# Self attention of a decoder layer in nine pieces on a table of steps, the value table built by copies, and the expert bias loaded elsewhere

**Profiler page.** One profiled execution on the slowest core, in us unless ns is written; L12 is line 12 of the kernel. 1 busy time (PEld: TensorE's weight loads), 2 busy tenths in 40 slices (PEclk: granted clock), 3 DMA queues, 4 the chain that ended last, 5 costly groups with the idle time before them and its releaser, 6 DMA issues.

```text
span 653.9 us, 10401 instructions
## 1 busy us (share of the span) xinstructions
PE 533.4 (82%) x3193; PEld 447.0 (68%) x3193; DVE 406.4 (62%) x1209; ACT 235.5 (36%) x780; POOL 240.1 (37%) x333
## 2 busy tenths in 40 slices
PE   1992795889689967998415999999999999999990
PEld 1581353656476546777305999999999999999980
DVE  3258139545945396497821367876777777777764
ACT  1100343354324432665102443344334434443430
POOL 4103010101010011020441266766766666666654
PEclk9956899899969996999756999999999999999995
DMA  7001993100000000000144666655665666566420
GB/s 224 0 1 24 352 367 126 41 8 6 12 1 9 8 10 8 9 24 16 36 153 179 190 200 205 227 205 181 217 229 193 203 214 229 199 216 228 161 58 17
DMA packets 41220, 81.47 MB, mean 125 GB/s; under 512 B 8118, under 2 KB 32704, under 8 KB 36046
## 3 DMA queue, kind: packets, MB, share of 16 engines
q1 hardware_dynamic: 35550, 67.99, 30.9%
q0 software_dynamic: 5616, 12.82, 6.5%
HBM read 66.17 MB, written 17.63 MB: 128 GB/s over the span
## 4 chain that ended last, share of the span: by engine, by line
PE 63%; DVE 19%; ACT 3%; issue 3%; DMA 2%; POOL 1%; POOLq 0%; SPq 0%; ACTq 0%; DVEq 0%
PE psum_a L1482 11%; PE psum_b L1482 10%; PE psum_c L1494 10%; PE psum_v L1494 10%; PE psum_b L1246 6%; PE psum_v L1351 3%; DVE front_then_w_ring L862 3%; PE psum_a L1320 3%; ACT work L672 2%; DMA front_weights_then_tail<-in_b 2%; PE psum_b L1253 1%; DVE score_max L952 1%; PE psum_m L1468 1%; PE psum_m L1366 1%; DVE front_then_w_ring L872 1%
## 5 line engine op out<-in xcount | busy, mean ns | idle before, releaser
L1482 PE MATMUL psum_a<-front_then_w_ring 128*128 128x128 f32 x640 | 77.4, 281 | 11.7 <-ACT front_then_w_ring L749 11.7
L1482 PEld LDWEIGHTS psum_a<-front_then_w_ring 128*128 128x128 f32 x640 | 77.2, 198 | 13.1 <-issue 12.1
L672 ACT ACTIVATE work<-psum_a,score_max 128x77 f32<-128x77 f32 x256 | 62.7, 340 | 51.0 <-DVE score_max L952 50.9
L760 ACT ACTIVATE front_then_w_ring<-psum_a,front_then_w_ring 128x128 f32<-128x128 f32 x160 | 45.7, 369 | 81.6 <-PE psum_a L1482 81.6
L1482 PEld LDWEIGHTS psum_b<-front_then_w_ring 128*128 128x128 f32 x608 | 70.8, 192 | 2.5 <-issue 1.6
L1494 PE MATMUL psum_v<-expert_w,front_then_w_ring 128*128 x320 | 72.4, 379 | 0.0
L1482 PE MATMUL psum_b<-front_then_w_ring 128*128 128x128 f32 x608 | 71.0, 275 | 1.4 <-ACT front_then_w_ring L749 1.4
L760 ACT ACTIVATE front_then_w_ring<-psum_b,front_then_w_ring 128x128 f32<-128x128 f32 x152 | 43.5, 368 | 72.4 <-PE psum_b L1482 72.4
L1246 PE MATMUL psum_b<-front_then_w_ring,front_weights_then_tail 128*128 128x512 f32 x128 | 65.6, 656 | 4.3 <-ACT front_then_w_ring L640 1.7
L1494 PE MATMUL psum_c<-expert_w,front_then_w_ring 128*128 x304 | 68.8, 379 | 0.0
L952 DVE TENSOR_REDUCE score_max<-psum_a 128x4 f32<-128x308 f32 x64 | 30.1, 471 | 60.7 <-PE psum_a L1323 60.4
(11 more groups left out here) (204 smaller groups left out, 890.7 us busy)
## 6 DMA issues: line engine op xcount, KB each, us to landing
front_then_w_ring<-in_w1b SPq DMA_DIRECT2D x39, 1028.0 KB
expert_w<-in_w SPq DMA_DIRECT2D x8, 1024.0 KB, 11.8
weighed_outputs<-routing SPq DMA_DIRECT2D x1, 4992.0 KB, 21.0
weighed_outputs<-work SPq DMA_DIRECT2D x39, 128.0 KB, 1.8
token_rows<-front_then_w_ring SPq DMA_DIRECT2D x16, 128.0 KB, 1.7
front_then_w_ring<-in_x SPq DMA_DIRECT2D x2, 512.0 KB, 7.1
second_buffers<-in_x SPq DMA_DIRECT2D x2, 512.0 KB, 5.6
front_weights_then_tail<-in_b SPq DMA_DIRECT2D x1, 1024.0 KB, 10.1
```

What stands on the lines that cost most here:

```text
L672: last = act.activation(prob[:, u % RING_U, at_k:at_k + SC], pa[:, H % 2, g * SC:(g + 1) * SC], ACT.Exp, bias=smax[:, j % 2, head:head + 1])
L760: last = act.activation(hidT[t % 2][:, c, :], src[:, n, q * P:(q + 1) * P], ACT.Gelu, bias=bias[:, c:c + 1])
L1482: last = pe.matmul(dst[:, n, q * P:(q + 1) * P], w1[:, k, c * P:(c + 1) * P], xtT[t % 2][:, k, :], start=(k == 0), stop=(k == KD - 1))
```

**Old kernel.**

| what | value |
|---|---|
| time, median of 3 runs (lowest, highest) | 649.7 us (648.65, 656.25) |
| the profiled execution: its own time, its span | 655.73 us, 653.9 us |
| mean granted TensorE clock | 0.907 |
| busy over the span | PE 82%, DVE 62%, ACT 36%, POOL 37% |
| 30 to 40 us: PE busy, instructions, clock | 10.00 us, 53, 0.54 |
| 40 to 50 us: PE busy, instructions, clock | 9.99 us, 32, 0.61 |
| 73 to 141 us (first chunk of steps): PE, DVE busy, clock | 52.30, 38.19 us, 0.95 |
| 141 to 205 us: PE, DVE busy, clock | 51.73, 38.49 us, 0.89 |
| 205 to 266 us: PE, DVE busy, clock | 49.17, 37.36 us, 0.89 |
| 266 to 320 us (no self attention left): PE, DVE busy, clock | 46.28, 39.99 us, 0.98 |
| 320 to 338 us (routing): PE busy, clock | 3.31 us, 0.50 |
| 338 to 360 us: PE busy, clock | 9.13 us, 0.61 |
| 360 to 650 us (experts): PE busy, clock | 276.34 us, 0.98 |

**Reference program.**

```python
# 1. additive "self attention" (a running sum along the sequence)
h = layernorm(x) * gamma + beta
keys, values = h @ Wk.T + bk, h @ Wv.T + bv
kw = exp((keys @ Wka.T + bka) / sqrt(256));  kw = kw / cumsum(kw, axis=1)
x1 = layernorm(x + cumsum(kw * keys, axis=1) * values)
# 2. cross attention, 16 heads of 16, on 77 context rows with a mask
x2 = layernorm(x1 + softmax(mask(Q(x1) @ K(ctx).T / 4)) @ V(ctx) @ Wo.T)
# 3. mixture of 8 experts, the best 2 of each token, gelu
out = layernorm(x2 + sum_e weight_e * (gelu(x2 @ w1[e].T + b1[e]) @ w2[e].T + b2[e]))
```

**Change tried.**

- Self attention works in nine pieces: tiles 0, 1, and 2 to 3 of chunk 0, then two tiles at a time. A table says at which of the 64 steps each stage of each piece stands. Pieces 0 and 1 are done in the prologue, pieces 2 and 3 there up to their exponentials. Each intermediate has two buffers of two tiles instead of one of four.
- The input is loaded by piece, ahead of the weights; each weight has its own semaphore; the constants are loaded from ScalarE's queue.
- The value table: one projection for each sequence into 77 rows (4 matmuls of 256 columns), an eviction, and 12 DMAs that copy the heads' rows to their places, in place of 48 matmuls with 32 columns and DVE copies. The key table's products go from DVE to GpSimd, each sequence's for itself; the two memsets ahead of it go from GpSimd to DVE.
- The input's normalisation goes from DVE to ScalarE, the product with the weights' reciprocals from DVE to GpSimd. LayerNorm's moments use `bn_aggr` in place of six small operations.
- `r2` and `x2c` have two places instead of four.
- `b2`, `lnw`, `lnb` (the experts' output bias and the last norm's constants) are loaded while cross attention runs, after tile 9's store, and not after the second expert tile's `w1`; ScalarE waits for `b2` at its first use and not ahead of the first expert tile.

```diff
+PIECES = ((0, 0, 1), (0, 1, 2), (0, 2, 4)) + tuple((n, j, j + 2) for n in range(1, CHUNKS) for j in (0, 2))
+AHEAD_OF_SCORES = {"moments": 23, "normalise": 21, "turn": 17, "keys": 16, "key_weights": 15, "sum": 12, "invert0": 11,
+                   "invert1": 10, "values": 10, "pool": 9, "times": 8, "attention": 8, "add": 6, "x1": 5, "x1_turn": 5, "queries": 4}
+FIRST_STEPS = {
+    2: {"invert0": 0, "invert1": 1, "pool": 2, "times": 2, "attention": 2, "add": 3, "x1": 4, "x1_turn": 4, "queries": 5},
+    3: {"sum": 5, "invert0": 6, "invert1": 7, "values": 5, "pool": 8, "times": 9, "attention": 9, "add": 11, "x1": 12, "x1_turn": 12,
+        "queries": 13}, ...
+def step_of(stage, p):
+    if p in FIRST_STEPS:
+        return FIRST_STEPS[p].get(stage)
+    return (p - 1) * 2 * QUADS - 2 - AHEAD_OF_SCORES[stage]
...
 sync:
-            load_chunk(0)
-            (gamma, beta, bk, bka, bv); wk, wka, wv -> weights_in
-            sp.wait_ge(made, MADE)
-            ctxT, mask, wxk, wxv, wq, wo, rw, rb -> ctx_in; load_chunk(1)
+            load_x(0); wka; load_x(1); ctxT, wxk, wxv -> ctx_in; load_x(2); wv; load_x(3)
+            mask -> ctx_in; wq; load_x(4); wo, rw, rb -> late_in
+            sp.wait_ge(zeroed, 2)
+            sp.wait_ge(v_evicted, 1)
+            for c in range(BLOCKS):
+                for h in BLOCK_HEADS[c]:
...
+                        sp.dma_start(vblk[at_row:at_row + k1 - k0, :, :, c, h * VW:h * VW + DK], v_rows[k0:k1, :, :, h, :]).then_inc(v_in, 16)
...
+                if t == 9:
+                    sp.wait_ge(qT_ready, NP)
+                    sp.dma_start(lnb_s, lnb.partition_broadcast(P)).then_inc(ln_in, 16)
+                    sp.dma_start(lnw_s, lnw.partition_broadcast(P)).then_inc(ln_in, 16)
+                    sp.dma_start(LATE[:, 0:E * D], b2.rearrange("e d -> (e d)").partition_broadcast(P)).then_inc(b2_in, 16)
...
                 load_w1(t)
-                if t == 1:
-                    sp.wait_ge(lg_ready, TILES)
-                    (the same three loads)
 gpsimd:
+            def weigh_keys(p, part):
...
+                pool.tensor_tensor(kw(p)[:, ks], kw(p)[:, ks], kexp(p)[:, ks], ALU.mult).then_inc(kw_ready, 1)
+            def keys_table(b):
...
+                    last = pool.tensor_tensor(kbd[:, b, c], heads, hmask..., ALU.mult)
+            for p in range(4):
+                input_rsqrt(p)
+            block_owners()
+            keys_table(0)
+            values_times_keys(0); weigh_keys(0, 0); values_times_keys(1); weigh_keys(1, 0); rsqrt(LN2, 0)
...
 scalar:
+            def input_normalise(p):
...
+                    last = act.activation(h0(p)[:, j, :], x_of(p)[:, j, :], ACT.Identity, scale=rstd, bias=shift)
...
             def weighed_bias(t):
+                if t == 0:
+                    act.wait_ge(b2_in, 16)
...
             act.preload_act_table(ACT.Gelu)
-            act.wait_ge(b2_in, 16)
             act.wait_ge(map_ready, MAPS)
             turned_rows(0)
 tensor:
+            def context_values():
                 for b in range(B):
-                    for (c, h), at_v in V_OF.items():
-                        shift = P + c * P - h * SC
-                        for k in range(KD):
-                            last = pe.matmul(pc[:, b, at_v:at_v + 2 * DK]..., ctx_s[:, k, b, shift:shift + P], wxv_s[:, k, :]...[:, :, h, :], ...)
+                    for k in range(KD):
+                        last = pe.matmul(pc[0:SC, 0, b * D:(b + 1) * D], ctx_s[:, k, b, :], wxv_s[:, k, :], ...)
...
-            normalised(0); keys(0); key_weights(0); context(); values(0, 0); values(0, 1)
-            turn_attention(0); x1_features(0); queries(0); scores(0); scores(1)
+            normalised(0); keys(0); context_keys(); key_weights(0); context_values(); normalised(1); keys(1)
+            values(0); key_weights(1); values(1); normalised(2); keys(2); key_weights(2); turn_attention(0)
+            normalised(3); keys(3); key_weights(3); x1_features(0); turn_attention(1); queries(0)
+            scores(0); scores(1); x1_features(1); queries(1); values(2)
+            for H in range(CHUNKS * STEPS):
+                attention_step(H)
```

More of the change, by code:

```diff
@@ new lines, in _ @@
+            load_weights(wq_s, wq, wq_in)
+            load_x(4)
+            load_weights(wo_s, wo, late_in)
+            load_weights(rw_s, rw, late_in)
+            sp.dma_start(rb_s, rb.partition_broadcast(P)).then_inc(late_in, 16)
+            sp.wait_ge(zeroed, 2)
+            sp.wait_ge(v_evicted, 1)
+            for c in range(BLOCKS):
+                for h in BLOCK_HEADS[c]:
+                    k0, k1 = max(c * P - h * SC, 0), min((c + 1) * P - h * SC, SC)
+                    at_row = h * SC + k0 - c * P
+                    with nc.allow_non_contiguous_dma(reason="16 values of a head and key"):
+                        sp.dma_start(vblk[at_row:at_row + k1 - k0, :, :, c, h * VW:h * VW + DK], v_rows[k0:k1, :, :, h, :]).then_inc(v_in, 16)
@@ L550, in rows_of_choice @@
                 pool.tensor_scalar(ext[:, ts, :, 2], higher[:, ts], float(NOWHERE), None, ALU.add).then_inc(ext_ready, 1)
[L552 to L556, removed]
+            for H in range(CHUNKS * STEPS):
+                if H % QUADS == 1 and H >= 9:
+                    x2_invert((H - 9) // QUADS)
+                if piece_at("sum", H) is not None:
+                    values_times_keys(piece_at("sum", H))
+                if piece_at("invert0", H) is not None:
+                    weigh_keys(piece_at("invert0", H), 0)
+                if piece_at("invert1", H) is not None:
+                    weigh_keys(piece_at("invert1", H), 1)
+                if piece_at("add", H) is not None:
+                    rsqrt(LN2, piece_at("add", H))
+                if piece_at("moments", H) is not None:
+                    input_rsqrt(piece_at("moments", H))
+                if H == RANKS_STEP + 1:
+                    rows_of_choice(0)
             x2_invert(14)
@@ L603, in _ @@
             pool.wait_ge(table_ready, 1)
-            for j in range(CT):
-                pool.wait_ge(x2_out[j], CHUNKS * 16)
+            for j in range(2):
+                pool.wait_ge(x2_out[j], TILES // 2 * 16)
             pool.wait_ge(ext_out, len(SETS) * 16)
@@ L632, in _ @@
         def _(act):
+            for dst, src in ((gam, gamma), (bet, beta)):
+                with nc.allow_non_contiguous_dma(reason="256 values, one per partition"):
+                    act.dma_start(dst[:, :], src.rearrange("(k p) -> p k", p=P)).then_inc(consts_in, 16)
+            act.dma_start(wk_s, wk.rearrange("(k p) n -> p k n", p=P)).then_inc(wk_in, 16)
+            for dst, src in ((bk_s, bk), (bka_s, bka), (bv_s, bv)):
+                with nc.allow_non_contiguous_dma(reason="256 values, one per partition"):
+                    act.dma_start(dst[:, :], src.rearrange("(k p) -> p k", p=P)).then_inc(consts_in, 16)
             act.wait_ge(consts_in, 5 * 16)
@@ L635, in _ @@
             act.wait_ge(bka_ready, 1)
-            def normalised(n):
-                act.wait_ge(hT_mm, n + 1)
+            def input_normalise(p):
+                act.wait_ge(LN1["rstd_ready"], p + 1)
+                if p >= 2:
+                    act.wait_ge(hT_mm, p - 1)
+                for j in range(tiles_of(p)):
+                    last = act.activation(h0(p)[:, j, :], x_of(p)[:, j, :], ACT.Identity, scale=LN1["rstd"][:, p % 2, j:j + 1],
+                                          bias=LN1["shift"][:, p % 2, j:j + 1])
+                last.then_inc(h0_ready, 1)
@@ new lines, in attention_step @@
+            def attention_step(H):
+                exponentials(H)
+                if H >= 1:
+                    turned_probs(H - 1)
+                if H % QUADS == 3 and H >= 7:
+                    turned_heads((H - 7) // QUADS)
+                if H % QUADS == 1 and H >= 13:
+                    output_features((H - 13) // QUADS)
+                if piece_at("key_weights", H - 1) is not None:
+                    key_weights(piece_at("key_weights", H - 1))
+                if piece_at("x1_turn", H - 1) is not None:
+                    x1_features(piece_at("x1_turn", H - 1))
+                if piece_at("queries", H - 1) is not None:
+                    queries(piece_at("queries", H - 1))
+                if piece_at("turn", H - 1) is not None:
+                    normalised(piece_at("turn", H - 1))
+                if piece_at("keys", H - 1) is not None:
+                    keys(piece_at("keys", H - 1))
+                if piece_at("normalise", H) is not None:
+                    input_normalise(piece_at("normalise", H))
+                if H == (CHUNKS - 1) * STEPS - 1:
+                    exponent(0)
+                if H == CHUNKS * STEPS - 2:
+                    exponent(1)
@@ L734, in exponent @@
                 act.activation(ex[:, t0:t0 + nt], ex[:, t0:t0 + nt], ACT.Exp).then_inc(ex_ready, 1)
-            for stage in (normalised, keys, key_weights, x1_features, queries):
-                stage(0)
```

(164 more changed lines are left out.)

661 lines of the change are left out of this document (289 added, 372 removed).

**Predicted.** The prediction took the prologue as bound by a chain of stages, and PE's sum in the steps as staying near. 649.7 - 32 (prologue) - 3 (steps) - 11 (experts' start) gave about 604 us, range 590 to 623.

**Outcome.** Change in run time: -13.5%.

The changed kernel takes 565.63 us (median of 10 runs, 563.9 to 569.05), against 655.44 us (648.65 to 658.36, 10 runs) of the kernel before beside it: a ratio of 0.8653, 95% interval 0.8619 to 0.8687. The forecast was 604 us, 590 to 623. Executions of one kernel differ with the granted clock (the kernel before takes about 650 us at a mean clock of 0.917 and 655 to 659 us at 0.905 to 0.910, and the profiled one, at 0.907, is of the slower kind), so its median was 655.44 us here and 651.04 and 650.57 us beside the two later groups of runs.

What follows compares the result with a forecast made beforehand.

Steps and rivals of the forecast that it cites:

- The step that failed: The 64 steps of cross attention: PE's sum stays near, waits shrink somewhat; 3 us less, uncertain by 10.
- the waits at the turned attention: PE's waits in the 64 steps, 11.5 us in all, claimed to shrink by half.
- those at the exponentials: PE's waits for exponentials in the 64 steps, 10.7 us, claimed to shrink a little.
- stages of two engines at one step: In the new table of the 64 steps: claimed to cost back some of the gain from shorter waits.
- The 52 us: PE's busy time out of 64 us in a chunk of the steps; its sum was claimed to stay near.
- The prologue: Start to first scores, called a chain, not a load: first scores at 41 us instead of 73.46, 32 us less.
- the context block: Prologue work, mostly the 48 value matmuls, claimed to hold PE until about 51.4 us in the kernel before.
- The start of the experts: ScalarE's 10.06 us wait for the b2 load before evicting the first turned rows goes whole: 11 us less.

**Why the prediction was wrong.**

**The main cause.** The forecast was 604 us, 590 to 623, and 565.63 us was measured. Of the 90.1 us that the span lost, 49.6 us lie in the 64 steps of cross attention, and they come from having two to three pieces of self attention under way at once in place of one. With a table that lets a piece start only after the one before is done, and all else as changed, the kernel took 614.45 us in place of 565.63 us: its steps were 231.1 us long, against 180.3 us with overlap and 229.9 us in the kernel before. That table also puts a piece's stages closer together (7 steps from the turned input to the queries, 13 with overlap, 14 in the kernel before with its pieces of four tiles), so that its total meets the kernel before's is partly chance; and four-tile pieces that overlap were not tried. Two thirds of the steps' gain are TensorE's waits (idle 42.0 us before, 8.6 us after), one third is its clock, which no longer fell behind them (0.93 to 1.00; busy time 188.0 to 171.7 us).

**The step that failed.** The prediction took TensorE as busy for about 52 of 64 us in a chunk, held that its sum stays near, expected the waits at the turned attention (11.5 us) to shrink by half and those at the exponentials (10.7 us) a little, and let stages of two engines at one step cost some of it back: 3 us less, uncertain by 10. The steps came out 49.6 us shorter. Three things were wrong in it:
- The 52 us were no floor. They held work done at the lower clock. Sixteen steps that took 68.4 us with 55.6 us busy at a clock of 0.90 came down to 48.4 us, all of them busy, at 1.00. The Trainium skill (Perfetto Trace Analysis, Identifying the Most-Contended Engine) says that TensorE's matmul busy share is a poor measure of how near it is to its limit, and to look, among other things, at its weight loads' share. The trace agrees: in those windows weight loads were busy for 39.7 of 68.4 us before (58%) and for 41.5 of 48.4 us after (86%).
- Only the named waits of self attention were cut, and the rest was left as the price of the steps. They went together: with one piece at a time TensorE was idle for 42.2 us again, 27.1 us of it waiting for exponentials, against 7.9 us with overlap. And in the kernel before they did not yield to being moved: with the reciprocals spread and three of TensorE's stages one step later the wait for the turned attention went from 11.5 us to nothing, the waits for exponentials rose from 16.1 to 33.6 us, all waits together stayed at 43 to 44 us, and the whole took 655.86 against 651.04 us (ratio 1.0052).
- The table was read for its tight places (two engines' stages at one step) and not for its distances. From the turned input to the queries it gives a piece 13 steps where a new piece comes every 8. The tight places cost little: the wait for the turned attention was 0.2 us.

**What did not cause it.** The length of DVE's blocks: with the first scan and both reciprocals at one step again, 4.8 us in a block, the steps of the profiled execution (568.42 us) were 3.6 us longer; the median was 573.36 us, and at like clocks it took 3 to 8 us more. The work taken off DVE: put back, it took 567.91 us, 2.3 us more and not clear of noise; moved alone in the kernel before, it brought 3 to 5 us (647.6 against 651.04 us, ratio 0.992). Each is small beside 49.6 us.

**The prologue**, forecast at 32 us less with first scores at 41 us, gave 28.7 us with first scores at 44.8. The main reason held: the 48 value products had filled TensorE for 17.5 us, from 27.5 to 45.0 us, and the four that replace them take 1.9 us; and time put there comes through (44 products of 32 columns added ahead of them took 6.2 us and delayed the first scores by 5.8 us). How the other 13 us divide was not measured. One reading was off: the forecast took the context block to hold TensorE until about 51.4 us, but it did so until 45.0 us; behind it came a projection of self attention (eight instructions), to 50.0 us, and then a wait for DVE. Why the scores came 3.8 us later than forecast was not tested; the first stages of piece 3 stand from 33.8 to 42.0 us ahead of them in the queue.

**The start of the experts**, forecast at 11 us less by taking the load of b2 from the chain, gave 11.1 us: from the first turned rows to the first product it went from 12.4 to 1.3 us.

**The range.** Its fast end, 590 us, rests on the steps' 3 us, give or take 10, with no way in it for them to end much faster. The room in that term was 42 us of idleness and some 16 us of slow clock, and both can be read from the trace of the kernel before.

**What to carry to other kernels.**

When two kinds of work are woven into one in-order list, compare for every block how long its chain is with how often a new block starts: if only one block is under way, the waits move when stages are moved, and do not go. As far as these runs show, half-size pieces with two buffers pay because they let two be under way, and not by being small: alone, one at a time, they left the steps at 231.1 us. The Trainium skill (Perfetto Trace Analysis, Optimization Strategy) advises that a kernel whose most contended engine changes over time may gain from interleaving its regimes. The trace agrees: in one stretch TensorE was busy for 12.52 and DVE for 4.35 of 14.32 us, and two stretches later TensorE for 8.10 and DVE for 8.94 of 13.38 us; with the pieces overlapped the steps took 49.6 us less. Before taking TensorE's busy time as a floor, look at the clock it was measured at.

**What the runs showed of the hardware.**

TensorE's clock was worth a third of the steps' gain. In the kernel before, the granted clock stood at 1.00 in steps where TensorE was busy for 18.65 of 20.73 us, at 0.78 in the four steps after, busy for 8.10 of 13.38 us, and at 0.80 in the four after those; the eight transposes that followed a wait of 3.8 us took 1.97 us, against 0.87 us at full speed. So idleness was paid twice in this kernel.

A small product of 32 columns took 182 ns for each instruction where the clock was 0.54 to 0.61 in most of the stretch, and about 70 ns at 1.00, more than the factor of two between the two levels, 1.2 and 2.4 GHz. The two kinds also differ in their operands (128 and 77 rows of weights), so the rest of the difference stays open.

GpSimd's large product held DVE up: an operation of DVE of 128x256 elements that otherwise takes 403 ns took 2.14 us where it met a GpSimd product of 128x1024.

```profile
159.89 2.35 POOL L451 TENSOR_TENSOR front_then_w_ring<-front_then_w_ring 128x1024 f32<-128x1024 f32 x1 [2.09 <-DVE front_then_w_ring L856]
```
```profile
160.24 2.14 DVE L917 TENSOR_SCALAR front_then_w_ring<-front_then_w_ring,routing 128x256 f32<-128x256 f32 x1
```

Both end within 0.2 us of each other (162.24 and 162.38 us). It happened with each of the three such products in the steps of the kernel before, every time on its chain of waits: at 228.66 us the same operation took 2.15 us, and at 96.34 us one of 16 columns that otherwise takes 175 ns took 1.75 us:

```profile
96.34 1.75 DVE L931 SCALAR_TENSOR_TENSOR prob_scale<-score_max,prob_sum_recip 128x16 f32<-128x16 f32 x1
```

That is 5 us in all. The Trainium skill (SBUF — State Buffer, Who interferes with whom) describes an exclusive lock on ports that the two engines share, held for a whole instruction; the trace agrees. In the changed kernel this product is 128x512 at most and takes 1.27 us, and the longest of the small operations took 0.59 us; so a few of the 49.6 us can come from here. They are not the main cause: the kernel with one piece at a time has the small products too, and its steps were no shorter than before.
